# Sorting graph edges by target node on Trainium2: digits of 94 and 34 instead of 95 and 33, keys kept twice side by side, and the counts turned around

## The chip, the cores and the metric

One core of one Trainium2 chip. The metric is the device time of one execution, in microseconds, as the median of three runs. Engines are named as in the profile: PE (matmuls; PEld its weight loads), DVE, ACT, POOL, SP. POOL issues the indirect DMAs, SP and ACT the plain ones.

## The reference, cut to what matters

103,125 edges, each with 32 numbers and a source node below 3125. For every node the sum, the maximum and the mean of its edges' rows are formed; a small two-layer network and a layer norm follow.

```python
row = edge_index[0]
seg_sum = jax.ops.segment_sum(edge_attr, row, num_segments=N)
seg_max = jax.ops.segment_max(edge_attr, row, num_segments=N)
cnt = jax.ops.segment_sum(jnp.ones((edge_attr.shape[0], 1), edge_attr.dtype), row, num_segments=N)
seg_mean = seg_sum / jnp.maximum(cnt, 1.0)
seg_max = jnp.where(cnt > 0, seg_max, 0.0)
h = jnp.concatenate([seg_sum, seg_max, seg_mean, u[batch]], axis=1)
h = jax.nn.relu(h @ W1 + b1)
return h @ W2 + b2
...
x = _layernorm(x + ...)
```

## The kernel before, in words

The kernel sorts the edges by node, then scans the sorted rows once (sum and maximum), then fetches each node's last row. Edges lie as 128 partitions by 806 columns of keys (`key_i`); a *batch* is 8 columns (`BT`), 1024 edges, and there are 100 batches and a rest of 6 columns. They go in three *parts* of 14, 64 and 22 batches (`PARTS`).

**Digits.** A key is split into a high digit `hi_b` (key // 33, below 95) and a low digit `lo_b` (key % 33). DVE does that in `split_keys` (L1114 to L1121), first for 120 columns, later for the other 686. For a batch, `one_hots` (L1044, L1048) compares a ramp `ramp_p`, 95 numbers in fp32 that lie in PSUM (`const_p`), with the digits and writes 128 columns a tile: 95 of the high digit, 33 of the low one.

**Counts.** For each part PE adds up, over its tiles, high one-hots (as weights) times low one-hots (streamed), which gives the table of counts, 95 by 33, in `misc_p` (L849, `count_batch`). DVE scans the table (L1182), copies it (L1183), PE adds the rows above (L928), and DVE writes the places where each node starts (L1186). Part 0 is counted first, and nothing can be placed before. Its 14 batches keep their one-hots (`kept`, in the program's tile `rs`). For part 0 alone the low one-hots are not made by DVE: POOL subtracts (L569, `lo_off`), ACT squares (L675) and takes relu(1 - square) (L679). Part 1's counts are spread among the places of part 0, about five batches of counts behind each batch of places (`AHEAD`); part 2's stand in the middle of the plan.

**Places.** For each batch: PE writes the batch's one-hots by tile (L862) and turns them (L868), ACT copies them (L655), DVE runs a scan over 33 x 9 columns (L1077) and splits it in two 16-bit parts (L1081, L1083), PE compares the edges of a tile with each other (L883, L884; the tile `match`), ACT sums that up to ranks (L666), PE looks up the entries (L893, L894; `entry_p`), DVE picks one (L1089, L1092) and adds the rank: `place` (L1097). Places lie in a ring of ten batches (`GB`).

**Scatter.** POOL then moves the rows with one indirect DMA for each column of 128 edges (L582), 793 in all. 9 + 4 batches let SP and ACT move one column row by row. When a part has landed, it is scanned on DVE (L1313, L1315) and its nodes fetched (L624 on POOL, L526 on SP); the parts are joined, and the small network ends the kernel.

The order is written by hand: `PLAN` is the common order of PE, ACT and DVE, `POOL_PLAN` and `SP_PLAN` are those of the other two. Engines wait for each other by counting semaphores: `c_hot` and `c_hot_lo` (one-hots for a count), `c_used` (a batch counted), `hist_read` and `offs_ready` (table), `place_ready`, `scattered`.

Of the kernel before, what the change touches and what calls it, by code (L numbers as in the profile page):

```python
# [146 lines left out]
def gnn_kernel(nc, x, src, edges, u, w1, b1, w2, b2, out):  # L147
# [28 lines left out]
    with ExitStack() as ctx:  # L176
# [382 lines left out]
        def _(pool):  # L559
# [6 lines left out]
            def offsets_lo(a, par, first=False):  # L566
                if not first:
                    pool.wait_ge(lo_sq_ready, a - 1)
                pool.tensor_tensor(lo_off[:, par, :, :], ramp_b[:, 0:LO].unsqueeze(1).to_broadcast([P, BT, LO]),  # L569
                                   lo_b[:, bass.ds(a * BT, BT)].unsqueeze(2).to_broadcast([P, BT, LO]),  # L570
                                   ALU.subtract).then_inc(lo_off_ready, 1)


            pool.wait_ge(keys_split, 1)
            offsets_lo(0, 0, True)
            offsets_lo(1, 1, True)
            with pool.Fori(1, batches(0)[1] // 2) as q:
                offsets_lo(q * 2, 0)
                offsets_lo(q * 2 + 1, 1)
# [69 lines left out]
        def _(act):  # L649
# [21 lines left out]
            def square_lo(a, par):  # L671
                act.wait_ge(lo_off_ready, a + 1)
                if not (isinstance(a, int) and a < 2):
                    act.wait_ge(c_hot_lo, a - 1)
                nc.scalar.activation(lo_sq[:, par, :, :], lo_off[:, par, :, :], ACT.Square).then_inc(lo_sq_ready, 1)  # L675

            def hot_lo(a, par):
                act.wait_ge(lo_sq_ready, a + 1)
                nc.scalar.activation(kept[:, a, :, HI:P], lo_sq[:, par, :, :], ACT.Relu, bias=1.0,  # L679
                                     scale=-1.0).then_inc(c_hot_lo, 1)  # L680
# [766 lines left out]
```

## Time and profile before

| | us |
|---|---|
| median of three runs | 1142.34 (1140.73 to 1143.35) |
| the profiled execution | 1139.65 |
| its span | 1137.8 |
| busy: POOL | 846.4 |
| busy: DVE | 748.2 |
| busy: PE | 581.2 |
| busy: ACT | 346.4 |

The span runs from the first to the last instruction that the profiler saw. "Busy" leaves out waits and the issuing of plain DMAs. A row of the timeline has the start, the length, the engine, the line, the operation with its output and inputs (partitions x elements and type), how many such instructions the row merges, and in brackets the idle time before it with what ended it. A length is from start to end; instructions of one engine may overlap by a little, so that the distance of two starts is the price of one in a stream.

### The profile page before, as it was taken

The numbers are of one execution on the slowest core, as the hardware profiler recorded it, in microseconds if no ns is written. First come the engines' busy times: TensorE is split into PE (matmuls) and PEld (weight loads), VectorE is DVE, ScalarE is ACT, GpSimd is POOL, SyncE is SP. The second block draws the span as 40 slices with busy tenths as digits, with TensorE's granted clock in tenths as the row PEclk, the third lists the DMA queues.
The fourth block names the chain that finished last, engine by engine and source line by source line (L and its number), as shares of the span: only waits on it lengthen the run. The fifth ranks groups of instructions, "written<-read, shape, count | busy, mean of one in ns | idle before, by whom it ended". The sixth has DMA issues, their size and how long they took to land.

```text
span 1137.8 us, 24343 instructions
## 1 busy us (share of the span) xinstructions
PE 581.2 (51%) x5868; PEld 506.7 (45%) x5871; DVE 748.2 (66%) x1948; ACT 346.4 (30%) x1784; POOL 846.4 (74%) x885
## 2 busy tenths in 40 slices
PE   6889777473674636344467545744323320710037
PEld 5788767362664535343457235733322220610014
DVE  8999887679764535343497564743369999761934
ACT  6333335252453333332404123632312210500013
POOL 4777777777777777777777777777777777777764
PEclk9999999555555555555555555655555555555567
DMA  3001010202212101011111010101157553303421
GB/s 118 14 15 38 15 39 14 101 14 100 85 33 15 38 16 39 15 38 38 27 26 39 14 38 15 37 15 38 34 167 256 195 180 116 111 13 126 174 87 46
DMA packets 45587, 72.26 MB, mean 64 GB/s; under 512 B 25969, under 2 KB 39754, under 8 KB 43804
## 3 DMA queue, kind: packets, MB, share of 16 engines
q10 hardware_dynamic: 5480, 39.94, 9.4%
q0 software_dynamic: 27584, 15.30, 6.4%
q1 hardware_dynamic: 12404, 15.76, 5.1%
q14 instruction: 85, 0.70, 0.3%
q8 instruction: 34, 0.56, 0.2%
HBM read 30.34 MB, written 40.60 MB: 62 GB/s over the span
## 4 chain that ended last, share of the span: by engine, by line
POOL 60%; issue 21%; DVE 12%; PE 4%; DMA 2%; POOLq 0%; ACT 0%; DVEq 0%
POOL sorted L582 57%; DVE hot_c L1044 3%; POOL got L624 2%; DVE rs L1313 2%; DVE rs L1315 2%; PE misc_p L849 1%; DVE hot_c L1048 1%; DVE const_p L1077 1%; PE entry_p L893 1%; DMA xs<-sorted 1%; DMA sorted<-rows,place 1%; PE entry_p L894 1%; DVE part L1081 1%; DVE part L1083 1%; DVE base L1092 1%
## 5 line engine op out<-in xcount | busy, mean ns | idle before, releaser
L582 POOL DMA_INDIRECT sorted<-rows,place x793 | 769.7, 971 | 251.7 <-issue 238.5
L666 ACT ACTIVATE rank_of<-match 128x128 bf16<-128x128 f32 x806 | 209.6, 291 | 456.3 <-PE match L884 186.7
L883 PE MATMUL match<-hot_t 128*128 128x128 bf16 x806 | 175.4, 304 | 174.5 <-ACT hot_t L655 173.3
L893 PE MATMUL entry_p<-part,hot_t 95*128 95x33 bf16 x806 | 113.3, 243 | 177.6 <-DVE part L1083 176.5
L883 PEld LDWEIGHTS match<-hot_t 128*128 128x128 bf16 x806 | 112.8, 142 | 195.9 <-issue 190.1
L893 PEld LDWEIGHTS entry_p<-part,hot_t 95*128 95x128 bf16 x806 | 98.9, 126 | 187.0 <-DVE part L1083 185.5
L666 ACT ACTIVATION_READ_ACCUMULATOR rank_of<-match 128x1 f32 x806 | 179.6, 223 | 0.0
L884 PE MATMUL match<-before,ident_b 128*128 128x128 bf16 x806 | 178.1, 308 | 0.0
L655 ACT COPY hot_t<-hot_tp 128x1024 bf16<-128x1024 bf16 (+1 forms) x101 | 102.5, 1015 | 200.4 <-PE hot_tp L868 187.5
L1097 DVE TENSOR_TENSOR place<-base,rank 128x8 uint32<-128x8 f32 (+1 forms) x101 | 16.9, 167 | 192.0 <-POOLq L590 92.7
L884 PEld LDWEIGHTS match<-before,ident_b 128*128 128x128 bf16 x806 | 114.9, 143 | 0.3 <-issue 0.3
L894 PE MATMUL entry_p<-part,hot_t 95*128 95x33 bf16 x806 | 113.5, 243 | 0.0
L894 PEld LDWEIGHTS entry_p<-part,hot_t 95*128 95x128 bf16 x806 | 100.2, 127 | 0.0
L868 PE MATMUL hot_tp<-ident_b,hot 128*128 128x128 bf16 x694 | 91.4, 309 | 2.9 <-issue 2.6
L1089 DVE TENSOR_TENSOR picked<-entry_p,hot 128x264 f32<-128x264 f32 (+1 forms) x87 | 37.6, 432 | 75.1 <-PE entry_p L894 63.3
L1044 DVE TENSOR_TENSOR hot_c<-const_p,hi_b 128x760 bf16<-128x760 f32 (+1 forms) x87 | 81.6, 938 | 3.8 <-PE misc_p L849 3.7
L849 PE MATMUL misc_p<-hot_c 128*95 128x33 bf16 x694 | 69.4, 247 | 25.0 <-DVE hot_c L1048 23.3
L1044 DVE TENSOR_TENSOR hot<-const_p,hi_b 128x760 bf16<-128x760 f32 (+1 forms) x87 | 81.4, 936 | 0.0
L1077 DVE TENSOR_TENSOR_SCAN const_p<-keep,steps_p 95x297 f32<-95x297 f32 x101 | 78.4, 776 | 3.7 <-DVE steps_p L1072 0.3
L849 PEld LDWEIGHTS misc_p<-hot_c 128*95 128x95 bf16 x694 | 62.2, 191 | 34.9 <-DVE hot_c L1048 26.0
L868 PEld LDWEIGHTS hot_tp<-ident_b,hot 128*128 128x128 bf16 x694 | 73.8, 149 | 4.9 <-issue 4.9
L862 PE MATMUL steps_p<-hot 128*95 128x33 bf16 x694 | 72.3, 272 | 0.6
(177 smaller groups left out, 881.5 us busy)
## 6 DMA issues: line engine op xcount, KB each, us to landing
sorted<-rows SPq DMA_DIRECT2D x1152, 0.1 KB
feat<-scanned SPq DMA_DIRECT2D x1125, 0.2 KB
scanned<-rs ACTq DMA_DIRECT2D x4, 4096.0 KB, 19.3
rows<-in_edge_attr SPq DMA_DIRECT2D x20, 640.0 KB
sorted<-rows,place POOLq DMA_INDIRECT x793
sorted<-rows ACTq DMA_DIRECT2D x512, 0.1 KB
xs<-sorted ACTq DMA_DIRECT2D x4, 2048.0 KB
scanned<-rs ACTq DMA_DIRECT2D x1, 4288.0 KB, 13.2
```

Of the source, the lines that this page charges most:

```text
L582: pool.indirect_dma_start(out=sorted_d[s], out_offset=bass.IndirectOffsetOnAxis(ap=place[0:n, slot, t:t + 1], axis=0), in_=rows[0:n, at, t ...
L655: nc.scalar.copy(hot_t[:, par, 0:nt, :].rearrange("p a b -> p (a b)"), hot_tp[:, 0:nt * P]).then_inc(hot_t_ready, 1)
L666: ins = nc.scalar.activation(rank_of[:, par, t, :], match[h][:, (t % (BT // 2)) * P:(t % (BT // 2) + 1) * P], ACT.Relu, accum_out=rank[:, ...
L849: ins = nc.tensor.matmul(misc_p[0:HI, 0:LO], one_hot[:, t, 0:HI], one_hot[:, t, HI:P], start=first and t == 0, stop=final and t == nt - 1)
L862: ins = nc.tensor.matmul(by_tile[:, :, t + 1], one_hot[:, t, 0:HI], one_hot[:, t, HI:P], start=True, stop=True)
L868: ins = nc.tensor.transpose(hot_tp[:, t * P:(t + 1) * P], one_hot[:, t, :], ident_b[:, :])
L883: nc.tensor.matmul(o, hot_t[:, par, t, :], hot_t[:, par, t, :], start=True, stop=False)
L884: ins = nc.tensor.matmul(o, ident_b[:, :], before[:, :], start=False, stop=True)
L893: nc.tensor.matmul(o, hot_t[0:HI, par, t, :], part1[0:HI, par, :, t], start=True, stop=False)
L894: ins = nc.tensor.matmul(o, hot_t[0:HI, par, t, :], part2[0:HI, par, :, t], start=False, stop=True)
L1044: ins = v.tensor_tensor(dst[:, 0:nt, 0:HI], ramp_p.unsqueeze(1).to_broadcast([P, nt, HI]), hi_b[:, bass.ds(c, nt)].unsqueeze(2).to_broadca ...
L1077: v.tensor_tensor_scan(runs_p[0:HI, :], keep[0:HI, :], steps_in, 0.0, ALU.mult, ALU.add).then_inc(dve_step, 1)
```

## The change

The digits are 94 and 34, so both one-hots have an even number of columns. `hi_b` and `lo_b` hold every digit twice, side by side, so that the comparison walks in pairs in all three operands. The ramp in PSUM is in 16 bits: 94 numbers in 47 words, copied from `ramp_b`. `key_f` is `key_i` itself, read as fp32. In part 0, DVE makes five of the fourteen low one-hots (batches 0, 3, 6, 9, 12), POOL and ACT nine. In all counts the low one-hot is now the weights and the high one is streamed, so that the table comes out as 34 by 94; DVE copies it out, PE turns it back into columns 192 to 225 of `misc_p`, and the rest goes on from there.

```diff
-LO = 33
+LO = 34
+OFFS, HIST = 128, 192
+DVE_LO = (0, 3, 6, 9, 12)
+ACT_LO = [a for a in range(KEPT) if a not in DVE_LO]
...
-        key_f = sb("key_f", [P, TILES])
+        key_f = key_i[:, :].bitcast(F32)
-        hi_b = sb("hi_b", [P, TILES], BF16)
-        lo_b = sb("lo_b", [P, TILES], BF16)
+        hi_b = sb("hi_b", [P, TILES, 2], BF16)
+        lo_b = sb("lo_b", [P, TILES, 2], BF16)
+        hist_t = sb("hist_t", [LO, HI])
-        ramp_p = const_p[:, 0:HI]
+        ramp_p = const_p[:, 0:HI // 2].bitcast(BF16)
...
+            for i, a in enumerate(ACT_LO):
+                if i >= 2:
+                    pool.wait_ge(lo_sq_ready, i - 1)
+                pool.tensor_tensor(lo_off[:, i % 2, :, :], ramp_b[:, 0:LO].unsqueeze(1).to_broadcast([P, BT, LO]),
+                                   lo_b[:, a * BT:(a + 1) * BT, 0:1].to_broadcast([P, BT, LO]),
...
-                if s == 0:
-                    pe.wait_ge(c_hot_lo, a + 1)
+                if s == 0 and a in ACT_LO:
+                    pe.wait_ge(c_hot_lo, ACT_LO.index(a) + 1)
-                    ins = nc.tensor.matmul(misc_p[0:HI, 0:LO], one_hot[:, t, 0:HI], one_hot[:, t, HI:P],
+                    ins = nc.tensor.matmul(misc_p[0:LO, 0:HI], one_hot[:, t, HI:P], one_hot[:, t, 0:HI],
...
+                    pe.wait_ge(hist_t_read, s + 1)
+                    nc.tensor.transpose(misc_p[0:HI, HIST:HIST + LO], hist_t[0:LO, :], ident[0:LO, 0:LO]).then_inc(hist_turned, 1)
...
-                ins = v.tensor_tensor(dst[:, 0:nt, 0:HI], ramp_p.unsqueeze(1).to_broadcast([P, nt, HI]),
-                                      hi_b[:, bass.ds(c, nt)].unsqueeze(2).to_broadcast([P, nt, HI]), ALU.is_equal)
+                def half(lo, n, key):
+                    by_two = lambda a: a.rearrange("p (h e) -> p h e", e=2)
+                    return v.tensor_tensor(dst[:, 0:nt, lo:lo + n].rearrange("p t (h e) -> p t h e", e=2),
+                                           by_two(ramp_p[:, 0:n]).unsqueeze(1).to_broadcast([P, nt, n // 2, 2]),
+                                           key[:, bass.ds(c, nt), :].unsqueeze(2).to_broadcast([P, nt, n // 2, 2]), ALU.is_equal)
+
+                ins = half(0, HI, hi_b)
+                return half(HI, LO, lo_b) if with_lo else ins
...
-                v.tensor_copy(hi_b[:, c], hi_f[:, c])
-                v.scalar_tensor_tensor(lo_b[:, c], hi_f[:, c], -float(LO), key_f[:, c], ALU.mult, ALU.add).then_inc(keys_split, 1)
+                two = lambda a: a[:, c].unsqueeze(2).to_broadcast([P, c1 - c0, 2])
+                v.tensor_copy(hi_b[:, c, :], two(hi_f))
+                v.scalar_tensor_tensor(lo_b[:, c, :], two(hi_f), -float(LO), two(key_f), ALU.mult, ALU.add).then_inc(keys_split, 1)
...
-                v.tensor_copy(ramp_p, ramp_i[:, 0:HI])
+                st.wait(dve)
+                v.tensor_copy(const_p[:, 0:HI // 2], ramp_b[:, :].bitcast(F32))
...
-                    v.tensor_tensor_scan(incl[0:HI, :], ones_lo[0:HI, :], misc_p[0:HI, 0:LO], 0.0, ALU.mult, ALU.add)
+                    v.tensor_copy(hist_t[:, :], misc_p[0:LO, 0:HI]).then_inc(hist_t_read, 1)
+                    dve.wait_ge(hist_turned, s + 1)
+                    v.tensor_tensor_scan(incl[0:HI, :], ones_lo[0:HI, :], misc_p[0:HI, HIST:HIST + LO], 0.0, ALU.mult, ALU.add)
```

How DVE's instructions stand in part 0's count, from the last step of the split to the first use of the table, before (in the names, `rs` is the tile that holds `kept`, and `const_p` the ramp):

```order
L1121 SCALAR_TENSOR_TENSOR lo_b<-hi_f,key_f 128x120
L1044 TENSOR_TENSOR rs<-const_p,hi_b 128x8x95 [waits keys_split]
L1044 TENSOR_TENSOR rs<-const_p,hi_b 128x8x95 x13
L1178 TENSOR_SCALAR keep<-slot_i 128x297 [waits made]
L1182 SCALAR_TENSOR_TENSOR incl<-ones_lo,misc_p 95x33 [waits c_used]
```

and now:

```order
L1124 SCALAR_TENSOR_TENSOR lo_b<-hi_f,key_i 128x240
L1046 TENSOR_TENSOR rs<-const_p,hi_b 128x8x94 [waits keys_split]
L1046 TENSOR_TENSOR rs<-const_p,lo_b 128x8x34
L1046 TENSOR_TENSOR rs<-const_p,hi_b 128x8x94 x3
...
L1046 TENSOR_TENSOR rs<-const_p,lo_b 128x8x34
L1046 TENSOR_TENSOR rs<-const_p,hi_b 128x8x94
L1182 TENSOR_SCALAR keep<-slot_i 128x306 [waits made]
L1186 COPY hist_t<-misc_p 34x94 [waits c_used]
L1188 SCALAR_TENSOR_TENSOR incl<-ones_lo,misc_p 94x34 [waits hist_turned]
```

Five low one-hots have come in among the fourteen high ones, and a copy with a wait stands ahead of the scan of the table.

PE in the same place, from the last batch of the count to the first comparison of edges, before:

```order
L849 MATMUL misc_p<-rs 95x33 [waits c_hot_lo,c_hot]
L849 MATMUL misc_p<-rs 95x33 x7
L928 MATMUL misc_p<-incl,above 95x1 [waits hist_read,const_ready]
L883 MATMUL match<-hot_t 128x128 [waits hot_t_ready]
```

and now:

```order
L847 MATMUL misc_p<-rs 34x94 [waits c_hot_lo,c_hot]
L847 MATMUL misc_p<-rs 34x94 x7
L926 MATMUL misc_p<-ident,hist_t 94x34 [waits hist_t_read,const_ready]
L928 MATMUL misc_p<-incl,above 94x1 [waits hist_read]
L881 MATMUL match<-hot_t 128x128 [waits hot_t_ready]
```

The output's shape is turned, and a transpose that waits for DVE's copy has come in.

## Rows read from the trace of the kernel before

**Rows 1.** The page: busy time by engine, and the chain that ended last.
```profile
PE 581.2 (51%) x5868; PEld 506.7 (45%) x5871; DVE 748.2 (66%) x1948; ACT 346.4 (30%) x1784; POOL 846.4 (74%) x885
...
POOL 60%; issue 21%; DVE 12%; PE 4%; DMA 2%; POOLq 0%; ACT 0%; DVEq 0%
```

**Rows 2.** The page's groups (busy, mean ns, idle before), then POOL's waits (total, times, longest).
```profile
L582 POOL DMA_INDIRECT sorted<-rows,place x793 | 769.7, 971 | 251.7 <-issue 238.5
...
POOL sorted L582 <- DVE place L1097: 12.2, 9, 9.8
```

**Rows 3.** Timeline of POOL: the first, third and last scatter.
```profile
24.67 1.14 POOL L582 DMA_INDIRECT sorted<-rows,place  x1 [9.81 <-DVE place L1097]
...
27.40 1.63 POOL L582 DMA_INDIRECT sorted<-rows,place  x1 [0.30 <-issue]
...
1036.45 1.09 POOL L582 DMA_INDIRECT sorted<-rows,place  x1 [0.30 <-issue]
```

**Rows 4.** Timeline, 3 to 19 us: part 0's count.
```profile
3.67 0.28 DVE L1121 SCALAR_TENSOR_TENSOR lo_b<-hi_f,key_f 128x120 bf16<-128x120 f32 x1
3.98 12.08 DVE L1044 TENSOR_TENSOR rs<-const_p,hi_b 128x760 bf16<-128x760 f32 x14
...
5.61 0.41 ACT L679 ACTIVATE rs<-lo_sq 128x264 bf16<-128x264 bf16 x1
...
9.12 8.50 PE L849 MATMUL misc_p<-rs 128*95 128x33 bf16 x96
...
15.62 0.73 ACT L679 ACTIVATE rs<-lo_sq 128x264 bf16<-128x264 bf16 x2
...
17.66 0.22 DVE L1182 TENSOR_TENSOR_SCAN incl<-ones_lo,misc_p 95x33 f32<-95x33 f32 x1 [1.37 <-PE misc_p L849]
17.80 0.16 DVE L1183 COPY hist<-misc_p 95x33 f32<-95x33 f32 x1
...
18.68 0.26 DVE L1186 SCALAR_TENSOR_TENSOR starts<-incl,misc_p,hist 95x33 f32<-95x33 f32 x1 [0.72 <-PE misc_p L928]
```

**Rows 5.** The chain that ended last, in order of time (start, us, what).
```profile
7.01 0.80 PE misc_p L849 x8
...
16.18 1.45 PE misc_p L849 x16
```

**Rows 6.** Timeline of DVE, 27 to 33 us: the second split's last step and batch 1's place.
```profile
27.33 0.85 DVE L1121 SCALAR_TENSOR_TENSOR lo_b<-hi_f,key_f 128x686 bf16<-128x686 f32 x1
...
32.41 0.17 DVE L1097 TENSOR_TENSOR place<-base,rank 128x8 uint32<-128x8 f32 x1
```

**Rows 7.** Timeline of DVE in a later step: a one-input comparison.
```profile
640.52 0.34 DVE L1265 TENSOR_SCALAR head_c<-ramp,hc_n 125x512 bf16<-125x512 f16 x1
```

**Rows 8.** Timeline of PE: streams of matmuls, rows 14 starts apart in each pair.
```profile
18.48 0.31 PE L884 MATMUL match<-before,ident_b 128*128 128x128 bf16 x1
...
19.97 0.31 PE L884 MATMUL match<-before,ident_b 128*128 128x128 bf16 x1
...
21.41 0.24 PE L894 MATMUL entry_p<-part,hot_t 95*128 95x33 bf16 x1
...
22.30 0.24 PE L894 MATMUL entry_p<-part,hot_t 95*128 95x33 bf16 x1
...
599.96 0.31 PE L884 MATMUL match<-before,ident_b 128*128 128x128 bf16 x1
...
601.46 0.31 PE L884 MATMUL match<-before,ident_b 128*128 128x128 bf16 x1
```

**Rows 9.** The page's clock in 40 slices of 28.4 us, and windows (PE, PEld, DVE, ACT, POOL busy; PEclk; DMA).
```profile
PEclk9999999555555555555555555655555555555567
...
1095.00:1100.00 5.00, 4.51 (x14) 1.88 (x16) 1.48 (x2) 0.37 (x2) 3.84 (x4) 0.65 0.12 22
1100.00:1105.00 5.00, 2.48 (x11) 1.06 (x10) 2.49 (x8) 0.57 (x1) 3.78 (x5) 1.00 0.10 21
```

More of the change, by code:

```diff
@@ L330, in gnn_kernel @@
         hist_read = sem("hist_read")
+        hist_t_read = sem("hist_t_read")
+        hist_turned = sem("hist_turned")
         offs_ready = sem("offs_ready")
@@ L564, in _ @@
             pool.iota(slot_i[:, :], pattern=[[0, LO], [1, SLOT]], base=0, channel_multiplier=0).then_inc(made, 1)
[L566 to L570, printed above, removed]
-                                   ALU.subtract).then_inc(lo_off_ready, 1)
[L574 to L579, printed above, removed]
+            pool.wait_ge(keys_split, 1)
+            for i, a in enumerate(ACT_LO):
[3 more added lines that the diff above has]
+                                   lo_b[:, a * BT:(a + 1) * BT, 0:1].to_broadcast([P, BT, LO]),
+                                   ALU.subtract).then_inc(lo_off_ready, 1)
             def scatter_tile(s, slot, at, t, n):
@@ L668, in rank_batch, with square_lo, hot_lo @@
                     ins.then_inc(rank_ready, 1)
[L671 to L679, printed above, removed]
+            def square_lo(i):
+                act.wait_ge(lo_off_ready, i + 1)
+                if i >= 2:
+                    act.wait_ge(c_hot_lo, i - 1)
+                nc.scalar.activation(lo_sq[:, i % 2, :, :], lo_off[:, i % 2, :, :], ACT.Square).then_inc(lo_sq_ready, 1)
+            def hot_lo(i):
+                act.wait_ge(lo_sq_ready, i + 1)
+                nc.scalar.activation(kept[:, ACT_LO[i], :, HI:P], lo_sq[:, i % 2, :, :], ACT.Relu, bias=1.0,
                                      scale=-1.0).then_inc(c_hot_lo, 1)
@@ L684, in _ @@
             nc.scalar.copy(row_f[:, :], row0[:, :]).then_inc(row_ready, 1)
-            a_end = batches(0)[1]
-            square_lo(0, 0)
-            for a in range(1, a_end):
-                square_lo(a, a % 2)
-                hot_lo(a - 1, (a - 1) % 2)
-            hot_lo(a_end - 1, (a_end - 1) % 2)
+            square_lo(0)
+            for i in range(1, len(ACT_LO)):
+                square_lo(i)
+                hot_lo(i - 1)
+            hot_lo(len(ACT_LO) - 1)
             def load_chunk(s, c):
@@ L926, in _ @@
                     pe.wait_ge(const_ready, 1 + (s > 0))
+                    pe.wait_ge(hist_t_read, s + 1)
+                    nc.tensor.transpose(misc_p[0:HI, HIST:HIST + LO], hist_t[0:LO, :], ident[0:LO, 0:LO]).then_inc(hist_turned, 1)
                     pe.wait_ge(hist_read, s + 1)
-                    nc.tensor.matmul(misc_p[0:HI, 64:65], above[0:HI, 0:HI], incl[0:HI, LO - 1:LO],
+                    nc.tensor.matmul(misc_p[0:HI, OFFS:OFFS + 1], above[0:HI, 0:HI], incl[0:HI, LO - 1:LO],
                                      start=True, stop=True).then_inc(offs_ready, 1)
@@ L1181, in _ @@
                         dve.wait_ge(table_out, 32 * s)
[L1182 to L1183 removed]
+                    v.tensor_copy(hist_t[:, :], misc_p[0:LO, 0:HI]).then_inc(hist_t_read, 1)
+                    dve.wait_ge(hist_turned, s + 1)
+                    v.tensor_tensor_scan(incl[0:HI, :], ones_lo[0:HI, :], misc_p[0:HI, HIST:HIST + LO], 0.0, ALU.mult, ALU.add)
+                    v.tensor_copy(hist[0:HI, :], misc_p[0:HI, HIST:HIST + LO]).then_inc(hist_read, 1)
                     dve.wait_ge(hist_read, s + 1)
                     dve.wait_ge(offs_ready, s + 1)
[L1186 removed]
+                    st.inc(v.scalar_tensor_tensor(starts[0:HI, s, :], incl[0:HI, :], misc_p[0:HI, OFFS:OFFS + 1], hist[0:HI, :],
                                                   ALU.add, ALU.subtract))
[L1188 removed]
+                    v.tensor_scalar(ends[0:HI, :], incl[0:HI, :], misc_p[0:HI, OFFS:OFFS + 1], None, ALU.add).then_inc(table_ready, 1)
                     st.wait(dve)
```

11 lines of the change are left out of this document (2 added, 9 removed).

## The prediction

> **What bounds the kernel now.** I read four views in this order.
>
> *The page.* POOL is the busiest engine (846.4 us, 74% of the span), and the chain that ended last is POOL for 60% of the span and "issue" for another 21%; DVE has 12% and PE 4% [rows 1]. "Issue" is the engine's own gap between instructions, so the next question is whose gap it is.
>
> *POOL's groups and waits.* It is POOL's: 793 scatters of 0.971 us, with 238.5 us of such gaps before them, 0.30 each. Against that stand 12.2 us of waits for DVE's places, of which one is 9.8 us and the other eight are 0.3 us each, the gap that is there anyway [rows 2].
>
> *POOL in order of time.* The 9.8 us are the wait before the first scatter, which starts at 24.67 us; the last one of 793 starts at 1036.45 us [rows 3]. So (1036.45 - 24.67) / 792 = 1.278 us a scatter, against 0.97 + 0.30 = 1.27 for an undisturbed one: there is hardly a hole in a thousand microseconds. From 24.67 us on, POOL is the clock of this kernel. Whatever DVE, PE or ACT save after that only fills the ring of places earlier.
>
> So the change is worth three things only: how much earlier the first scatter starts, whether it disturbs a scatter, and whether it leaves POOL without places later.
>
> **The change, part by part. 1: the way to the first scatter.** Now DVE splits the keys (last step at 3.67 us), makes fourteen high one-hots from 3.98 to 16.06 us (0.863 us each), and POOL and ACT make the low ones, ACT's last ending at 16.35 [rows 4]. PE counts at ACT's pace at the end; its last 16 matmuls take 1.45 us from 16.18 (less 0.25 of latency, 0.080 apart), and DVE's scan of the table starts at 17.66 [rows 4, 5].
>
> *Split.* The last step takes 0.28 us for 120 elements and 0.85 for 686 [rows 4, 6], so 1.0 ns an element and 0.16 fixed. 120 more in it are +0.12, 120 more in the copy of the high digits about +0.10, and the new wait between the two constants about +0.08. One-hots begin at 4.28, 0.3 later.
>
> *DVE's one-hots.* Of the 0.863 us, 760 elements at 1.0 ns are 0.77 and 0.09 is fixed. All three operands are now 16 bits wide and in pairs. No row here shows a two-input instruction with a 16-bit operand in PSUM, so the price lies between one element a step (0.85 for 752, 0.36 for 272) and two (0.47 and 0.23). I take two: the nearest row with 16 bits on both sides, though one input and in SBUF, does 512 elements in 0.34 [rows 7]. One stays as a rival. 14 x 0.47 + 5 x 0.23 = 7.7, so DVE is done at 12.0 instead of 16.06.
>
> *ACT's low one-hots.* Nine instead of fourteen: 14 take 11.7 us to 16.35, 0.83 apiece, so ACT ends near 16.35 - 5 x 0.83 + 0.3 = 12.5. POOL's share goes with it; it waits for the first place anyway.
>
> *PE, which is what is late next.* A count now loads 34 columns of weights and streams 94 where it loaded 95 and streamed 33. What does that cost? With 128 columns of weights and 128 streamed the starts are 0.107 us apart (14 of them in 1.49 us near 19 us, in 1.50 near 600); with 128 and only 33 streamed they are 0.064 apart (0.89 / 14) [rows 8]. The moving side thus costs 0.107 / 128 = 0.83 ns a column, and 94 columns 0.078 us: almost exactly the 0.080 of now. The page's granted clock is 0.9 or more until about 199 us and half of that near 600, for the same 0.107 [rows 9], so I do not believe the early figure and take the lower level (1.2 GHz). PE starts batch 1's count when ACT's first low one-hot, which is now batch 1's, is there: 5.61 + 0.41 + 0.3, and 0.15 to get going, 6.47 instead of 7.01. From there to batch 2's first count it is 2.1 us as now (7.01 to 9.12, the two turns of batch 0 between) [rows 4, 5], and from 8.57 us come 96 counts without a stop: the last starts at 8.57 + 95 x 0.078 = 16.0 and ends at 16.3. That is 1.3 us before 17.66, not the 5 us that DVE and ACT save. Bounds for the spacing: 0.064 and 0.107 [rows 8], that is 1.4 us less and 2.7 us more.
>
> The Trainium skill bears on this (TensorE: Matmul & The Clock Gate, Part 3, The mechanism): a weight load overlaps a running matmul only where the row groups differ. All 128 rows are used here, so by it the 34 columns would come on top, about 0.107 a count by my estimate, and the sum would be 2.7 us higher. The 128-and-128 pairs speak against it: their 0.107 is used up by the 128 streamed columns alone at 0.83 ns.
>
> *The way back.* The table now comes out turned, so DVE copies it (0.22, from the 0.16 of the copy at 17.80 with 61 more elements) and PE turns it back. A trip DVE to PE to DVE is in the rows: the copy ends at 17.96, the next DVE step starts at 18.68, 0.72 [rows 4]. +0.94.
>
> *Wider tables* (306 for 297, 34 for 33, in seven steps up to the place): +0.08.
>
> First scatter: -1.3 + 0.94 + 0.08 = **-0.3 us**, at 24.4.
>
> *The clock.* New is that PE streams columns for 7.5 us without a hole. At the end of the run the clock stands at its upper level (2.4 GHz) 5 us after a stream of back-to-back matmuls starts: 1.00 in the second window, 0.65 in the first, in which PE is busy 4.51 of 5 us [rows 9]. If it rises halfway through the counts, 48 of them at 0.04 to 0.06 save 0.9 to 1.8; if not, 0. I take **-0.5**.
>
> **2: a disturbed scatter.** The scatter at 27.40 us took 1.63 instead of 0.97, while DVE ran the last split step with two inputs in SBUF for 0.85 us [rows 3, 6]: POOL lost 0.66, three quarters of the step. It becomes 1372 elements, 1.54 us, and costs 1.2: **+0.6** (0 if POOL loses no more than now, 0.9 with the longer copy ahead of it).
>
> **3: the supply.** Batch 1's place is written at 32.41 [rows 6], while POOL can use it only from 24.67 + 8 x 1.27 + 0.8 = 35.6. The doubled split adds 0.7 + 0.6 ahead of it; 1.9 us of cover are left. After that each batch has about five one-hot pairs less time on DVE and the cover grows. Later: nothing, POOL's ring is full. If this cover were gone, every late place would cost its full lateness.
>
> **4: the tail.** The gathers, the scans, SP's queue and the layers behind the last scatter are untouched and start from POOL: 0.
>
> Sum: -0.3 - 0.5 + 0.6 = -0.2 us. The profiled execution took 1139.65 (span 1137.8), 2.7 below the median of 1142.34; the terms are fixed times, so I move the median: **1142.1**. About 0.2% (2.3 us) is what a measurement here can tell from no change, so this is no change.
>
> **Rivals.**
> *A: DVE's one-hots do not go two at a time* (the change doesn't do what it says). Then DVE needs 14 x 0.85 + 5 x 0.36 = 13.7 us and ends at 18.0; PE's last eight end at 19.0, 1.4 later than now. 1.4 + 0.94 + 0.08 + 0.6 = +3.0: 1145.3, slower. It decides as soon as DVE ends after 15.3. For it: the constant stays in PSUM, and no row shows the fast form there. The Trainium skill (VectorE: DVE Perf Modes, The perf-mode tier table) has it as a rule: a two-tensor op with any operand in PSUM runs at one element a cycle; by it this rival is the outcome. Another page of the Trainium skill (Vector Engine (DVE) Microarchitecture Reference, 5.1 Performance modes) reports the paired mode on trn2 with one source in PSUM. No row of this trace decides between them. 12%.
> *B: the clock rises early in the counts.* Then PE follows ACT and ends at 13.4: -4.3 + 0.94 + 0.08 + 0.6 = -2.7: 1139.6, faster. For it: the rise in [rows 9]. Against: it must rise within 2 us of the counts' start. 9%.
> *C: the fast one-hots hold up POOL* as the split does: 64 + 87 + 23 pairs of them after the first scatter, 0.70 us each at three quarters, +91: 1233. Against: the one-hots of now, with one input in PSUM too, leave the scatters' mean at 0.971. 3%.
> *D: the forecast*, 76%.
>
> **How the numbers follow.** B is the faster side: with the edge of D 0.10. A, C and the upper spacing of PE are the slower side: 0.16. The rest, 0.74, is within 0.2%. The range goes from 1139.8 (PE at 0.064, no disturbed scatter, or most of B) to 1145.4 (A, or the upper spacing); outside it are C and the rest of B.
>
> **What would show it.** Right: first scatter at 23.5 to 24.5; high one-hots near 0.55 us long; DVE idle for about 4 us before it copies the table; counts 0.078 apart; one scatter near 28 us of about 2.2; 1.27 apart afterwards. Wrong: a first scatter before 22.5 or after 26; POOL waiting for places after 30 us; scatters over 0.97 in number beside one-hots.

## The result, and the profile after

| | before | after |
|---|---|---|
| median, same chip, 20 runs each | 1140.91 (1139.80 to 1144.96) | 1138.60 (1136.15 to 1142.51) |
| ratio | | 0.9978, 95% interval 0.9968 to 0.9988 |
| profiled execution (span) | 1139.65 (1137.8) | 1141.09 (1139.3) |
| first scatter starts | 24.67 | 21.11 |
| last scatter starts | 1036.45 | 1034.61 |
| from there to the end | 101.35 | 104.69 |

The change is faster by 0.22%, 2.5 us by the ratio. The forecast was no change, 1142.1, and the time lies outside its range. Of the 3.5 us between 1142.1 and 1138.6, 1.4 are not the change's: the kernel before was itself that much below its three earlier runs. Counted from its own base, 1142.34, the lower edge of the range was a gain of 2.5 us, just where the ratio puts the change. By the ratio it is a small gain all the same, and the chance given to one was 0.10.

The profiled execution of after is one of its longer ones, so the two profiles can't be compared by their ends. They are compared by sections: up to the first scatter, the scatters, and what is behind them.

**The page.** DVE has lost 88 us of work, PE 27, and POOL nothing. As in [rows 1], that tells little of the time.

```profile
PE 553.9 (49%) x5871; PEld 478.5 (42%) x5874; DVE 660.0 (58%) x1956; ACT 343.2 (30%) x1774; POOL 845.9 (74%) x880
...
PEclk7887755555555555555555555555555555555576
```

**Up to the first scatter.** The timeline from 3 to 22 us answers to [rows 4].

```profile
3.82 0.40 DVE L1124 SCALAR_TENSOR_TENSOR lo_b<-hi_f,key_i 128x240 bf16<-128x240 f32 x1
4.26 0.55 DVE L1046 TENSOR_TENSOR rs<-const_p,hi_b 128x752 bf16<-128x752 bf16 x1
4.73 0.29 DVE L1046 TENSOR_TENSOR rs<-const_p,lo_b 128x272 bf16<-128x272 bf16 x1
4.93 1.45 DVE L1046 TENSOR_TENSOR rs<-const_p,hi_b 128x752 bf16<-128x752 bf16 x3
...
8.83 4.73 PE L847 MATMUL misc_p<-rs 128*34 128x94 bf16 x96
...
11.23 0.54 DVE L1046 TENSOR_TENSOR rs<-const_p,hi_b 128x752 bf16<-128x752 bf16 x1
11.82 0.73 ACT L678 ACTIVATE rs<-lo_sq 128x272 bf16<-128x272 bf16 x2
13.60 0.25 DVE L1186 COPY hist_t<-misc_p 34x94 f32<-34x94 f32 x1 [1.61 <-PE misc_p L847]
14.00 0.20 PE L926 MATMUL misc_p<-ident,hist_t 34*94 34x34 f32 x1 [0.43 <-DVE hist_t L1186]
14.24 0.22 DVE L1188 TENSOR_TENSOR_SCAN incl<-ones_lo,misc_p 94x34 f32<-94x34 f32 x1 [0.39 <-PE misc_p L926]
...
19.95 0.17 DVE L1099 TENSOR_TENSOR place<-base,rank 128x8 uint32<-128x8 f32 x1
21.11 1.15 POOL L581 DMA_INDIRECT sorted<-rows,place  x1 [10.15 <-DVE place L1099]
```

Three high one-hots in a row take 1.45 us, so one is worth (1.45 - 0.55) / 2 = 0.45. DVE is done at 11.77, ACT at 12.55: both close to the forecast (12.0 and 12.5). What is new is the row of PE: 96 counts in 4.73 us, where the forecast had 7.7. The scan of the table starts at 14.24 instead of 17.66, and the first scatter 3.56 us earlier. From the table's scan to the first scatter it is 6.87 us, 0.14 less than before, where wider tables were to cost 0.08 more.

Two pieces of that stream, from the timeline of PE: the counts that touch 9.2 to 9.6 us, and those that touch 11.2 to 11.6 us.

```profile
8.97 0.91 PE L847 MATMUL misc_p<-rs 128*34 128x94 bf16 x9
...
11.02 0.75 PE L847 MATMUL misc_p<-rs 128*34 128x94 bf16 x14
```

A count alone is 0.29 us long in the first and 0.22 in the second. So they are (0.91 - 0.29) / 8 = 0.078 us apart at 9 us, exactly as forecast, and (0.75 - 0.22) / 13 = 0.041 at 11 us. Between the two the granted clock goes from its lower to its upper level: the trace's record of the clock has its first entry at 10.05 us, upper level, and the next at 16.88, lower; and the starts of the counts go from 0.079 to 0.042 apart at 10.06. The windows by microsecond, of line L847 alone, show the same (in brackets the counts that touch the window). The fourth window below, of all engines, has the fall: 0.94 is half the clock in its last 0.12 us. The column PEclk is no witness there: it reads 1.00 at 9 us too, where the record has no entry yet. In the kernel before the first entry is at 200.8 us, so its first seven slices of 9 [rows 9] are such a default too, and the forecast was right not to believe them.

```profile
9.00:10.00 1.00, 1.00 (x16) 1.00 (x15) 1.00 0.79 172
10.00:11.00 1.00, 1.00 (x27) 1.00 (x25) 1.00 0.26 63
11.00:12.00 1.00, 1.00 (x29) 1.00 (x26) 1.00 0.26 109
...
16.00:17.00 1.00, 0.00 (x0) 0.00 (x0) 0.97 (x2) 1.00 (x10) 0.00 (x0) 0.94 0.16 66
```

**The first scatters.** Timeline of POOL and of DVE's split, 22 to 31 us, which answers to [rows 3, 6].

```profile
22.56 0.98 POOL L581 DMA_INDIRECT sorted<-rows,place  x1 [0.31 <-issue]
...
23.84 1.21 POOL L581 DMA_INDIRECT sorted<-rows,place  x1 [0.30 <-issue]
...
24.13 1.57 DVE L1124 SCALAR_TENSOR_TENSOR lo_b<-hi_f,key_i 128x1372 bf16<-128x1372 f32 x1
...
25.35 1.19 POOL L581 DMA_INDIRECT sorted<-rows,place  x1 [0.30 <-issue]
...
26.85 0.97 POOL L581 DMA_INDIRECT sorted<-rows,place  x1 [0.30 <-issue]
...
30.02 0.17 DVE L1099 TENSOR_TENSOR place<-base,rank 128x8 uint32<-128x8 f32 x1
```

The split is 1.57 us long (1.54 forecast), but two scatters share it and lose 0.24 and 0.22: 0.46 together, where the single one before lost 0.66 and the forecast had 1.2. The second profile of before (e1) has the 0.66 again, and every other profile of a changed kernel the 0.23 and 0.22. Afterwards POOL waits for no place again: 11.4 us in 5 waits, 10.2 of them the first.

```profile
POOL sorted L581 <- DVE place L1099: 11.4, 5, 10.2
```

**The scatters.** From first to last they take 1013.50 us, 1.72 more than before: a scatter is 0.973 us on the mean instead of 0.971, all along. So of the 3.56 us at the start 1.84 are left at the end of the scatters.

**Behind them** 104.69 us pass instead of 101.35. The windows of after, 1120 to 1135 us, then those of before (columns as in [rows 9]):

```profile
1120.00:1125.00 5.00, 2.77 (x13) 1.83 (x12) 2.09 (x10) 1.35 (x5) 3.78 (x5) 0.78 0.23 51
1125.00:1130.00 5.00, 5.00 (x17) 3.39 (x17) 2.17 (x11) 1.66 (x6) 0.44 (x1) 0.50 0.22 61
1130.00:1135.00 5.00, 4.33 (x16) 3.14 (x15) 2.54 (x13) 2.99 (x12) 0.00 (x0) 0.50 0.13 38
```

```profile
1120.00:1125.00 5.00, 3.12 (x19) 2.08 (x20) 2.61 (x12) 1.54 (x4) 3.78 (x5) 1.00 0.23 55
1125.00:1130.00 5.00, 4.94 (x22) 3.35 (x21) 2.98 (x16) 2.39 (x8) 1.61 (x2) 0.66 0.27 71
1130.00:1135.00 5.00, 2.59 (x15) 1.69 (x14) 3.79 (x21) 3.46 (x16) 0.00 (x0) 1.00 0.19 51
```

In after, PE works at 0.50 in the last 15 us and is the engine that the end waits for; before, mostly at 1.00. No code differs there. Whether it is the change or chance needed runs.

So there were four questions: what the turned counts give by themselves and through the clock, whether the pairs are what makes the one-hots fast, what the longer split costs, and what the end is.

### The profile page after: what moved, and what is told of

The parts are those of the page before. It is cut to its first block, busy times and chain, and to the rows that moved or that the text cites. A ratio compares the mean times of both kernels' runs of the same rounds, so it can differ in the third digit from the quotient of the medians.

```text
span 1139.3 us, 24301 instructions
## 1 busy us (share of the span) xinstructions
PE 553.9 (49%) x5871; PEld 478.5 (42%) x5874; DVE 660.0 (58%) x1956; ACT 343.2 (30%) x1774; POOL 845.9 (74%) x880
## 4 chain that ended last, share of the span: by engine, by line
POOL 54%; issue 19%; DVE 10%; PE 8%; DMA 4%; ACTq 2%; ACT 1%; another core or an unknown queue 1%; POOLq 0%; DVEq 0%
POOL sorted L581 51%; DVE rs L1319 2%; DVE rs L1321 2%; POOL got L623 2%; DMA sorted<-rows,place 2%; PE misc_p L847 2%; ACTq L739 2%; DMA xs<-sorted 1%; DVE hot_c L1046 1%; PE entry_p L891 1%; PE entry_p L892 1%; PE match L881 1%; DVE const_p L1079 1%; PE match L882 1%
## 5 line engine op out<-in xcount | busy, mean ns | idle before, releaser
L891 PE MATMUL entry_p<-part,hot_t 94*128 94x34 bf16 x806 | 115.7, 244 | 217.3 <-DVE part L1085 215.4
L891 PEld LDWEIGHTS entry_p<-part,hot_t 94*128 94x128 bf16 x806 | 98.8, 126 | 229.2 <-DVE part L1085 226.7
L882 PE MATMUL match<-before,ident_b 128*128 128x128 bf16 x806 | 175.1, 306 | 0.0
L892 PE MATMUL entry_p<-part,hot_t 94*128 94x34 bf16 x806 | 116.3, 245 | 0.0
L892 PEld LDWEIGHTS entry_p<-part,hot_t 94*128 94x128 bf16 x806 | 100.6, 127 | 0.0
L1091 DVE TENSOR_TENSOR picked<-entry_p,hot 128x272 f32<-128x272 f32 (+1 forms) x87 | 38.3, 441 | 104.9 <-PE entry_p L892 103.1
L1079 DVE TENSOR_TENSOR_SCAN const_p<-keep,steps_p 94x306 f32<-94x306 f32 x101 | 80.3, 796 | 3.9 <-DVE steps_p L1074 0.5
L860 PE MATMUL steps_p<-hot 128*94 128x34 bf16 x694 | 70.3, 266 | 0.0
L847 PE MATMUL misc_p<-hot_c 128*34 128x94 bf16 x694 | 52.7, 246 | 23.9 <-DVE hot_c L1046 22.9
L860 PEld LDWEIGHTS steps_p<-hot 128*94 128x94 bf16 x694 | 63.8, 199 | 0.1
L623 POOL DMA_INDIRECT got<-scanned,at_n x50 | 48.5, 970 | 18.5 <-issue 14.9
L847 PEld LDWEIGHTS misc_p<-hot_c 128*34 128x34 bf16 x694 | 41.8, 122 | 34.2 <-DVE hot_c L1046 21.9
```

Source lines behind the costliest of these rows:

```text
L623: pool.indirect_dma_start(out=got[:, s - 1, j, :] if s else feat[:, j, 0:FR], out_offset=None, in_=scanned_d[s], in_offset=bass.IndirectOf ...
L847: ins = nc.tensor.matmul(misc_p[0:LO, 0:HI], one_hot[:, t, HI:P], one_hot[:, t, 0:HI], start=first and t == 0, stop=final and t == nt - 1)
L860: ins = nc.tensor.matmul(by_tile[:, :, t + 1], one_hot[:, t, 0:HI], one_hot[:, t, HI:P], start=True, stop=True)
L882: ins = nc.tensor.matmul(o, ident_b[:, :], before[:, :], start=False, stop=True)
L891: nc.tensor.matmul(o, hot_t[0:HI, par, t, :], part1[0:HI, par, :, t], start=True, stop=False)
L892: ins = nc.tensor.matmul(o, hot_t[0:HI, par, t, :], part2[0:HI, par, :, t], start=False, stop=True)
```

## The experiments

What each profile showed, in us. "Clock" is the first entry of the clock's record, where it lies before the end of the counts, "mean of one" the mean length of a scatter, "end" the time from the start of the last scatter. "-" means that there was no entry before 40 us. The ratio is to the kernel before on the same chip.

| run | clock | first scatter | mean of one | end | ratio (95%) |
|---|---|---|---|---|---|
| before | - | 24.67 | 0.971 | 101.35 | |
| after | 10.05 | 21.11 | 0.973 | 104.69 | 0.9978 (0.9968, 0.9988) |
| e1 before again | - | 24.66 | 0.970 | 100.45 | 1.0012 (1.0000, 1.0024) |
| e2 after again | 10.63 | 21.37 | 0.973 | 101.63 | 0.9977 (0.9963, 0.9991) |
| e3 counts not turned | - | 23.54 | 0.969 | 104.31 | 0.9988 (0.9975, 1.0000) |
| e4 ramp in 32 bits | 10.83 | 26.62 | 0.974 | 101.41 | 1.0019 (1.0009, 1.0028) |
| e5 early stream | 7.84 | 21.08 | 0.971 | 104.37 | 0.9971 (0.9961, 0.9981) |
| e6 split three times | 12.43 | 22.21 | 0.971 | 101.54 | 1.0002 (0.9992, 1.0013) |
| e7 one copy of the digit | 11.74 | 26.57 | 0.970 | 101.93 | 1.0025 (1.0012, 1.0038) |
| e8 stream, six by DVE | 7.18 | 20.23 | 0.970 | 99.54 | 0.9960 (0.9948, 0.9972) |
| e9 cold end | 9.74 | 21.07 | 0.970 | 104.46 | 1.0001 (0.9990, 1.0013) |
| e10 warm end | 12.27 | 22.14 | 0.970 | 99.96 | 0.9970 (0.9957, 0.9982) |
| e11 e8 and warm end | 7.34 | 20.23 | 0.972 | 100.01 | 0.9955 (0.9939, 0.9970) |
| e12 after once more | 12.79 | 22.38 | 0.969 | 105.02 | 0.9968 (0.9956, 0.9981) |

### e1 and e2: both kernels again

No edit.

> The kernel before, unchanged, for a second profile. Three things are open: the execution profiled after the change is 3.3 us longer behind the last scatter than the one before, its scatters come 2.5 ns apart more each (1.84 us less gained at the last scatter than 3.56 at the first), and the runs of both kernels fall in two groups some 3.5 us apart. Theory: all three are luck of an execution; then here the first scatter starts within 0.1 us of 24.67, the mean scatter differs from 0.9716 us by up to 0.002, and the tail is near 101.4 or 104.7 us, with the clock of PE at its lower level behind the last gather where it is long. Rival: they belong to the change; then this profile has 24.67, 0.9716 and 101.4 again. Ratio 1.00 in either.

> The changed kernel, unchanged. Theory (the clock of PE rose in the counts, 1.4 us into the 96): first scatter at 21.1 to 22.5, depending on when it rises, since the rise is in no fixed relation to the program; ratio 0.9965 to 0.9985. Rival (a fixed gain): first scatter at 21.1 within 0.1. Drift of the scatters: if 2.5 ns each again while the kernel before has none, it belongs to the change.

The gain is there again (0.9977), and the start: 21.37 beside 24.66. The end is 101.63 this time, so a long end does not belong to every execution of the change. The ratio of e1 to the same kernel, 1.0012, is how far such a comparison can be off.

### e3: counts not turned

```diff
-                    ins = nc.tensor.matmul(misc_p[0:LO, 0:HI], one_hot[:, t, HI:P], one_hot[:, t, 0:HI],
+                    ins = nc.tensor.matmul(misc_p[0:HI, HIST:HIST + LO], one_hot[:, t, 0:HI], one_hot[:, t, HI:P],
...
-                    nc.tensor.transpose(misc_p[0:HI, HIST:HIST + LO], hist_t[0:LO, :], ident[0:LO, 0:LO]).then_inc(hist_turned, 1)
...
-                    v.tensor_copy(hist_t[:, :], misc_p[0:LO, 0:HI]).then_inc(hist_t_read, 1)
-                    dve.wait_ge(hist_turned, s + 1)
```

> The change with the counts as they were: the high digit as weights (94 columns), the low one streamed (34), no copy and no turning back. Theory: PE's spacing is 0.079 us by the weights and the clock does not rise, so the counts end at 8.9 + 96 x 0.079 + 0.2 = 16.7, the table's scan starts there without the way back, and the first scatter comes near 23.7, 1.0 before the kernel before and 2.6 behind the change: ratio 0.999. Rival (DVE's and ACT's time saved is what counts, PE follows): counts end near 13.6 as in the change and the first scatter is at 20.5: ratio 0.9965.

From the timeline of PE and of DVE and POOL:

```profile
8.59 7.83 PE L847 MATMUL misc_p<-rs 128*94 128x34 bf16 x96
...
16.46 0.22 DVE L1184 TENSOR_TENSOR_SCAN incl<-ones_lo,misc_p 94x34 f32<-94x34 f32 x1 [4.46 <-PE misc_p L847]
...
23.54 1.14 POOL L581 DMA_INDIRECT sorted<-rows,place  x1 [12.60 <-DVE place L1097]
```

The clock stays down and the counts stay (7.83 - 0.26) / 95 = 0.080 apart. All that the faster one-hots give alone is 24.67 - 23.54 = 1.1 us; DVE, done at 11.77, then waits 4.46 us for PE. Turning the counts around, with its way back paid, gives another 1.2 to 2.5 (first scatters at 22.38 to 21.07, in the table), and nearly all of it by the clock, since at the lower level the turned counts are 0.078 apart, hardly less. The rows separate e3 from the change; the times do not (0.9988 and e2's 0.9977, both on one chip, with intervals that overlap).

### e4 and e7: without 16 bits, without pairs

e4 puts the ramp back in fp32; e7 keeps 16 bits and reads every digit from one copy.

```diff
-        ramp_p = const_p[:, 0:HI // 2].bitcast(BF16)
+        ramp_p = const_p[:, 0:HI]
```

```diff
-                                           key[:, bass.ds(c, nt), :].unsqueeze(2).to_broadcast([P, nt, n // 2, 2]), ALU.is_equal)
+                                           key[:, bass.ds(c, nt), 0:1].unsqueeze(2).to_broadcast([P, nt, n // 2, 2]), ALU.is_equal)
```

> The change with the ramp in PSUM in 32 bits; the digits still doubled. Theory: one-hots fall back to one element a step, 0.85 and 0.36 us, DVE ends the fourteenth at 17.9, the counts end at 18.8, and the first scatter is at 26.3: 1.7 behind the kernel before, 5.2 behind the change; ratio 1.001 to 1.002. Rival (32 bits in one operand keep the fast form): first scatter as in the change, 21.1.

> The change with 16 bits in all operands, but the digit read from one of its two copies (inner step 0) instead of in pairs. Theory: one-hots take 0.85 and 0.36 us as with the 32-bit ramp, first scatter near 26.6. Rival (16 bits alone are enough): 0.47 and 0.21 and a first scatter at 21.1 to 21.4, so that keeping the keys twice was for nothing. Either way this shows whether the mean scatter is 0.9734 us again (as in both profiles of the change and with the 32-bit ramp) or 0.970 to 0.9716 (the kernel before and the one with the high digit as weights).

The same three high one-hots, in the timeline of DVE of e4, then of e7:

```profile
5.52 2.63 DVE L1046 TENSOR_TENSOR rs<-const_p,hi_b 128x752 bf16<-128x752 f32 x3
```

```profile
5.46 2.62 DVE L1046 TENSOR_TENSOR rs<-const_p,hi_b 128x752 bf16<-128x752 bf16 x3
```

Both are (2.62 - 0.94) / 2 = 0.84 apart instead of 0.45. Here the fast form needed both: the ramp in 16 bits, as the digits and the output are, and the digit read as two real neighbours; the same element read twice is not enough. Both are slower than before, by 0.19% and 0.25%: this is what rival A, forecast at +3.0 us, would have been.

### e5: an early stream

29 useless matmuls of 128 columns ahead of the first count and behind it, so that the clock rises sooner.

```diff
+                        def stream(n):
+                            for _ in range(n):
+                                nc.tensor.matmul(entry_p[:, 0:P], ident_b[:, :], ident_b[:, :], start=True, stop=True)
+                        pe.wait_ge(const_ready, 1)
+                        stream(22)
...
+                            if a == 0:
+                                stream(7)
```

> The change, with a stream of matmuls of no use (ident_b by ident_b, 128 columns, into entry_p) ahead of the counts: 22 before batch 0 and 7 between batches 0 and 1, some 3.1 us of PE's time at 0.107 us, from 2.6 us on. Theory (PE's clock rises while it streams columns without holes, and its rate then decides when the count ends): the clock rises some 3 us earlier, near 7 us, the counts are 0.042 apart from there and catch up with ACT, whose last low one-hot ends at 12.6; count ends at 13.1, first scatter at 20.6, 0.5 earlier than in the change. Rival (the rise has another cause, or is luck): rise at 10 to 10.7 us as in the two profiles of the change, and the first scatter 0 to 0.3 us later by the work added.

The clock rose at 7.84 us instead of 9.7 to 12.8, before the stream of counts began at 8.53. The counts come in two pieces:

```profile
8.53 3.50 PE L847 MATMUL misc_p<-rs 128*34 128x94 bf16 x72
12.38 1.16 PE L847 MATMUL misc_p<-rs 128*34 128x94 bf16 x24 [0.35 <-ACT rs L678]
```

PE now waits for ACT's last but one low one-hot, made at 12.24, and the last three batches, 24 counts, take 1.16 us from 12.38. So the counts end at 13.54, where 13.1 was expected, and the first scatter is at 21.08, not at 20.6: ACT, not PE, sets it now. That is no earlier than in after (21.11), whose clock rose at 10.05, and the ratio, 0.9971, lies among the change's own three.

### e6: the split's last step three times

```diff
+                for _ in range(2 if c0 else 0):
+                    st.inc(v.scalar_tensor_tensor(lo_b[:, c, :], two(hi_f), -float(LO), two(key_f), ALU.mult, ALU.add))
+                    st.wait(dve)
```

> The change, with the last step of the second split (two inputs in SBUF, 1372 elements, 1.57 us) done three times in a row instead of once, in place. Theory from the change's profile (POOL lost 0.23 and 0.22 us on two scatters beside it): each further one costs POOL 0.2 to 0.5 us, so 0.4 to 1.0 together, and batch 1's place comes 3.2 us later, at 33.2, still ahead of the 32.9 to 33.6 at which POOL wants it or late by at most 0.5. Ratio 0.998 to 0.999. Rival (my prediction's price, three quarters of the step): 1.2 us each, 2.4 together, ratio 1.000.

Timeline of POOL, 24 to 37 us:

```profile
24.94 1.20 POOL L581 DMA_INDIRECT sorted<-rows,place  x1 [0.30 <-issue]
26.45 1.19 POOL L581 DMA_INDIRECT sorted<-rows,place  x1 [0.31 <-issue]
27.94 1.32 POOL L581 DMA_INDIRECT sorted<-rows,place  x1 [0.30 <-issue]
29.57 1.32 POOL L581 DMA_INDIRECT sorted<-rows,place  x1 [0.31 <-issue]
...
35.34 0.96 POOL L581 DMA_INDIRECT sorted<-rows,place  x1 [1.91 <-DVE place L1099]
```

Two more steps of 1.6 us cost POOL 0.35 each directly. They cost more through the supply: batch 1's place comes at 34.36 instead of 30.02 (1.1 of that because this execution's first scatter is at 22.21, 3.2 by the steps), and POOL stands 1.91 - 0.30 = 1.6 us, where at most 0.5 was expected. Together 2.3 us, and the kernel is where before was (1.0002 instead of 0.9978). That is the ratio that the rival named, but not by its price of 1.2 us a step. The cover of this one place is thin: in after it is written at 30.02, and its first scatter starts one scatter behind the one at 30.67, at 31.94; with the 1.0 to 1.2 us from a place to its scatter (34.36 to 35.34 here, 19.95 to 21.11 in after) it could come 0.8 to 0.9 us later and no more.

### e8: the early stream, and six low one-hots by DVE

```diff
-DVE_LO = (0, 3, 6, 9, 12)
+DVE_LO = (0, 3, 5, 7, 9, 12)
```

(and the stream of e5)

> The early stream of the run before last, and DVE makes six low one-hots (batches 0, 3, 5, 7, 9, 12), ACT eight instead of nine. In the early stream's run ACT was last (12.55 us) and PE's counts ended 1.0 us after it. If the slowest maker of one-hots sets the end there, ACT now ends at about 12.55 - 0.83 = 11.7 and DVE at 11.77 + 0.2 = 12.0; counts end near 12.7, the turned table is copied near 13.0, and the first scatter starts at 20.4 to 20.6 us instead of 21.08; the whole is 0.996 to 0.997 of before. The rival, that PE at the upper level is itself the limit by then (96 counts at 0.04 to 0.05 us from 8.9 us), leaves the first scatter at 20.9 to 21.1.

```profile
8.26 4.43 PE L847 MATMUL misc_p<-rs 128*34 128x94 bf16 x96
...
11.44 0.53 DVE L1052 TENSOR_TENSOR rs<-const_p,hi_b 128x752 bf16<-128x752 bf16 x1
...
12.73 0.25 DVE L1192 COPY hist_t<-misc_p 34x94 f32<-34x94 f32 x1 [0.53 <-PE misc_p L847]
...
20.23 1.14 POOL L581 DMA_INDIRECT sorted<-rows,place  x1 [10.13 <-DVE place L1105]
```

And from the chain that ended last:

```profile
7.71 3.81 DVE rs L1052 x10
...
11.53 1.17 PE misc_p L847 x24
```

PE (12.69), ACT (11.70) and DVE (11.97) are now done within a microsecond. The counts wait only once, for DVE's one-hots: the 72nd and the 73rd start 0.30 us apart, and the last 24 go from 11.53. The first scatter starts at 20.23, a little better than expected. The rival, PE as the limit at 20.9 or later, fell. The ratio, 0.9960, is below all three of the change, but its interval overlaps theirs.

### e9 and e10: the end, cold and warm

At the end PE works in bursts between DVE's blocks, with useless matmuls in between (`keep_warm`, L996). e9 takes them away, e10 makes more of them.

```diff
-WARM_0, WARM = 18, 4
+WARM_0, WARM = 0, 0
```

```diff
-WARM_0, WARM = 18, 4
+WARM_0, WARM = 18, 7
```

> The changed kernel without the useless matmuls in the last 45 us (WARM_0 = WARM = 0 instead of 18 and 4). The theory: the times of both kernels lie in two groups some 3.5 us apart because PE's clock in the last 20 us is at its upper level in some executions and at the lower one in others. Then without them PE stays at 0.50 from 1095 us to the end, every execution lies in the slower group or above (1141 us and more on a chip where before has 1141; ratio to before 1.000 to 1.003), the executions scatter less, and the time behind the last scatter is 104 us or more. The rival, that the groups come from something else (DMA, the drift of the scatters), leaves both groups and the ratio at about 0.998, tail 101 to 102.

> The changed kernel with WARM = 7 instead of 4: 5 useless matmuls instead of 3 ahead of each block's transposes in the last 30 us. If the slow group is a clock that falls while PE waits, more executions have the upper level to the end: tail about 101, fewer executions in the upper group, ratio to before 0.997. If the useless matmuls themselves delay PE's real ones (each takes 0.21 to 0.43 us), or the clock falls whatever PE does, the tail is 102 to 105 us and the ratio 0.998 to 1.001.

The windows of e9, then of e10:

```profile
1120.00:1125.00 5.00, 4.86 (x15) 2.60 (x13) 3.56 (x17) 1.87 (x5) 2.54 (x3) 0.50 0.24 54
1125.00:1130.00 5.00, 4.41 (x16) 3.39 (x16) 1.98 (x10) 2.01 (x9) 0.00 (x0) 0.50 0.15 45
```

```profile
1120.00:1125.00 5.00, 3.97 (x20) 2.19 (x20) 2.61 (x12) 1.97 (x6) 3.78 (x5) 1.00 0.25 58
1125.00:1130.00 5.00, 4.18 (x27) 3.00 (x25) 4.22 (x21) 3.77 (x16) 0.06 (x1) 1.00 0.28 78
```

Cold, the granted clock is 0.50 from 1095 us to the end, the end takes 104.46, and eleven executions lie within 1138.42 to 1140.26, where the kernel before had 1137.42 to 1143.12. Warm, it is 1.00 from 1100 to 1130 us and the end takes 99.96. The two ran on one chip, and their ratios, 1.0001 and 0.9970, are 3.5 us apart with intervals that do not touch. Beside the change's own ratios the 0.9970 is no gain that these runs resolve. In the table every end of 104.3 or more (after, e3, e5, e9, e12) has 0.50 in the last windows, and every one up to 102 has the upper level in most of them. So the level of PE's clock in the last 20 us is worth 3.7 us on the mean, 2.4 to 5.5 between two single profiles. Executions of the change get one or the other (after and e12 the lower level, e2 the upper). Both profiles of the kernel before had the upper one; whether it falls as often there, two profiles can't tell. What decides it in one execution stays open; in after it fell, at 1122.8, while PE waited 2.23 us for DVE, from 1121.2 on.

### e11 and e12: everything together, beside the change

> Both ends together: the early stream, six low one-hots by DVE, and WARM = 7 in the tail. If the parts add (0.996 of before for the first, and for the warmer tail the 0.997 of its own run against 0.998 for the change as it is), the first scatter starts at 20.2 to 21, the tail is near 100 us, no execution of more than 8 lies 3 us above the others, and the ratio to before is 0.995. If the six-low version's gain already came from a tail that happened to stay warm, the ratio is 0.996 as before.

> The changed kernel again, on the same chip as the version with both ends warm, to compare the two directly. First scatter at 21.1 to 22.3 us depending on when the clock rises in the counts, ratio to before 0.998, times in two groups some 3 us apart; if the drift of the scatters (0.9733 instead of 0.9715 us on the mean, in two profiles of this kernel out of two) belongs to this program it is there a third time, if it is chance the mean may be 0.971.

e11's median is 1134.75 (6 runs), e12's 1135.88 (12 runs), before 1139.73 on the same chip. Both ends together beat the kernel before by 0.45%. Against the change itself the lead is 1.1 us in the medians, and the intervals (0.9939 to 0.9970 and 0.9956 to 0.9981) overlap: whether it is faster than the change isn't settled, though the largest of its few executions, 1136.08, is 4 below the largest of e12. Beside e8 (0.9960) the warmer end brought nothing that these runs resolve. e12 also answers the question of the scatters: the same program has a mean of 0.969 here and 0.973 in the first profile. So the 1.7 us that after lost there, as e2 did, come and go with the execution and are no part of the change; what makes them, the runs don't tell.

## Why the prediction was wrong

**The step that failed is the clock** ("it rises halfway through the counts ... I take -0.5", and rival B's "it must rise within 2 us of the counts' start", 9%). The forecast costed 96 counts at 0.078 us. 0.078 is right at the lower level (measured 0.078 at 9 us). But in every profile of a kernel with turned counts the clock rose among them or before them. With the change's own start of the program and its fast one-hots there are six such profiles, with the rise at the times below, and the counts are 0.041 apart from there. The table was there at 13.60 instead of 16.3, and what happened is rival B (-2.7 us) in three of these six, 0.9 to 1.8 us into the stream, which starts at 8.83. In the other three the rise came 3.4 to 4.0 us into it, about halfway, the case that the forecast named; there the term was mis-sized, for such a rise gave the 1.8 us that stood as its bound and not the 0.5 that was taken. How early the clock rises sets the first scatter:

| clock rises | 9.74 (e9) | 10.05 (after) | 10.63 (e2) | 12.27 (e10) | 12.43 (e6) | 12.79 (e12) |
|---|---|---|---|---|---|---|
| first scatter | 21.07 | 21.11 | 21.37 | 22.14 | 22.21 | 22.38 |

From after to e12 a microsecond later costs (22.38 - 21.11) / (12.79 - 10.05) = 0.46 us, which is what the two spacings give, 1 - 0.041 / 0.078 = 0.47. A rise before 10 us gives hardly more: in e9, as in e5, the counts then wait for ACT. Without a rise, turned counts would start the scatters near 23.54 + 0.64 = 24.2, an estimate from e3 and the way back; so the clock gave 1.8 to 3.1 us where 0.5 was taken, with 1.8 as its bound. The row that spoke for it was in hand: at the end of the run the clock rose within 5 us of the start of a dense stream [rows 9], and the turned counts are a stream of that kind. That an early rise was the less likely case had no row behind it but the slow stream of before. e3 is the counterpart: the same place, 0.080 apart and as free of holes, with 34 columns streamed, and no rise. So which operand is streamed decides it here; why, the runs don't tell. e3 is one profile, beside two of the kernel before without a rise and eleven with turned counts that all have one.

**The disturbed scatter** was mis-sized: +0.6 forecast, -0.2 measured (0.46 us lost instead of 0.66). The loss was taken as three quarters of the step's length. What the rows show is a loss for each scatter that runs beside it, 0.22 to 0.35, and 0.66 in both profiles of before; why that is larger stays open.

**Right**: the split (4.28 forecast, 4.26 measured); the one-hots (0.47 and 0.23 forecast, 0.45 and 0.20 apart); DVE's end (12.0, 11.77) and ACT's (12.5, 12.55); POOL as the clock from the first scatter on; no wait for places. The forecast's 1.9 us of cover for batch 1's place is there too (30.02 to 31.94), but 1.0 to 1.2 of it is the way from a place to its scatter, which the forecast left out; e6 found the end of the rest. The Trainium skill's rule that a two-tensor op with an operand in PSUM runs at one element a cycle (VectorE: DVE Perf Modes, The perf-mode tier table) does not hold for these one-hots: 752 elements in 0.45 us with the ramp in PSUM. The other page of the Trainium skill (Vector Engine (DVE) Microarchitecture Reference, 5.1 Performance modes) lists two-tensor ops under the paired mode, if all operands have two-byte types and a step of one. The trace agrees, and e4 and e7, which break one condition each, show where the rule's price comes back: 0.84 us. The line on one source in PSUM that the forecast took from there is about the shortest streams, of two elements.

**Weight loads**: spacing of 0.078 with 34 columns of weights, as argued from the pairs in [rows 8]; the 0.107 that the other reading gave did not appear. The Trainium skill's rule on overlap (TensorE: Matmul & The Clock Gate, Part 3, The mechanism), as the forecast took it for counts that use all 128 rows, is not borne out by the 0.078: loads of 34 columns add nothing that can be seen at the lower level.

**The way back**: 13.60 to 14.24 is 0.64, where 0.94 was forecast (copy, turn and scan overlap by 0.3 more than the trip taken as the model). **The tail**: the 0 is not shown and not refuted. The three profiles of the change have ends of 104.69, 101.63 and 105.02, the two of before 101.35 and 100.45, so the profiles alone would say later by 2.9 on the mean. But an end is at one of two levels, and the times show no more long executions than before: of 20 each, the four longest lie 2.4 us or more above the median in both kernels.

**The sum.** In the three profiles of the change the first scatter starts at 21.11, 21.37 and 22.38, on the mean 3.05 before 24.67; with 0.2 less disturbance that is 3.25. The three ratios give 2.5, 2.6 and 3.6 us (0.22%, 0.23% and 0.32% of 1140). The account closes if the scatters and the end are the same on the mean; single profiles differ in them by 1.7 and 3.3 us, so it is no closer than that.

## What to carry to other kernels

Ask of a stream on PE that stands on the critical path which of the two levels of the clock it will have, and treat that as a term with both outcomes, not as a small correction: the same 96 counts took 7.8 us with the narrow operand streamed and 4.7 to 6.0 with the wide one. Read the level from the spacing of like instructions; a clock column that has no record yet shows full speed. When one engine on such a path is sped up, ask in turn who is the last: here DVE, then PE, then ACT (e5), then DVE again (e8), and each needed its own small edit. And where one execution differs from another by more than the change is worth, compare profiles by sections, never by their ends.

## What was not expected of the hardware

- A comparison of two inputs, one of them in PSUM, took 0.45 us for 752 elements with 16 bits in all operands and the digit kept twice. With the same digit read twice from one copy, or with the ramp in 32 bits, it took 0.84.
- A 1.6 us step of DVE with two inputs in SBUF cost each indirect DMA beside it 0.22 to 0.35 us on POOL, and the 0.85 us step of the kernel before 0.66; the later one-hots at the fast pace, with one input in PSUM, cost it nothing visible (mean 0.969 to 0.974 with fast or slow one-hots alike).
- Programs that are the same up to there see PE's clock rise anywhere from 9.74 to 12.79 us of the run.
- In the last 15 us PE is at the lower level or mostly at the upper one, worth 2.4 to 5.5 us. With one to three more useless matmuls a block it was up in two profiles out of two, with the usual number in seven of eleven, and without any it was down in the one profile taken.
